# One-hot products in place of scattered writes for the experts' table, and a new order of the first norms

## What was changed

Each row's place is split into its tile `hif` and its position in the tile `lof`. Before, the place was turned into an address, and 32 indirect DMAs wrote the row numbers into a table in DRAM, which was cleared at the start and read back into `gidx`. Now VectorE makes, for each 128 rows, a 128x128 one-hot matrix of `lof` and two sets of 39 columns that are non-zero where `hif` is the tile (one holds the number of the 128-row block, one the row within it), and TensorE multiplies them; four blocks are summed in a PSUM bank, and VectorE adds the eight sums. h0 is written over xn in its own buffer, so that the eight stores wait for no buffer and the router doesn't wait for the stores. The second group's and the third group's moments and first norm statistics stand in the first weave, and the projections of unit 1 behind the turns of group 1. `experts(0)` takes stages 1 to 6 instead of 2 to 7, the second weights are loaded in stage 7 instead of 8, and `experts(1)` takes stages 8 to 13 (33 steps each, the rest in the last) instead of 9 to 13 (39 each). The loads of each expert's first weights wait for the buffer of the batch with its number instead of for all of them.

```diff
...
 GROUPS = ((0,), (1, 2, 3), (4, 5, 6, 7))
-OUT = (3, 3, 2)
 GROUP = {_b: _i for _i, _g in enumerate(GROUPS) for _b in _g}
...
     u = UNITS0
     for _ in chain(e.moments_of(0), e.guess(0), e.ones(0, 2), e.turns(0)):
         pass
-    weave(e, chain(e.project_unit(u[0]), steps(4), e.project_unit(u[1]), e.affinities(0), steps(24)),
-          chain(e.moments_of(1), e.ones(2, 4), e.guess(1), steps(4), e.turns(1)))
-    weave(e, e.maxp(u[0]), chain(e.moments_of(2), e.guess(2), steps(4), e.turns(2)),
-          chain(steps(14), e.twices(0), e.twices(1)), e.bias2())
+    weave(e, chain(steps(4), e.project_unit(u[0]), steps(20)),
+          chain(e.moments_of(1), e.guess(1), e.moments_of(2), e.guess(2), e.ones(2, 4), e.affinities(0)))
+    weave(e, chain(steps(10), e.maxp(u[0])),
+          chain(e.turns(1), e.project_unit(u[1]), e.turns(2)),
+          chain(steps(30), e.twices(0), e.twices(1)), e.bias2())
     w0 = e.weights(0)
     first, second = e.experts(0), e.experts(1)
     for i in range(16):
...
         if i < NB:
             lanes.append(e.base(i))
         if i == 0:
-            lanes += [chain(e.twices(2), e.route()), chain(steps(12), take(w0, 6))]
-        if i == 1:
-            lanes += [e.scatter(), w0]
-        if 2 <= i < 8:
-            lanes.append(take(first, 39 if i < 7 else 80))
-        if i == 8:
+            lanes += [chain(e.route(), e.places()), chain(e.twices(2), w0)]
+        if 1 <= i < 7:
+            lanes.append(take(first, 39 if i < 6 else 80))
+        if i == 7:
             lanes.append(e.weights(1))
-        if 9 <= i < 14:
-            lanes.append(take(second, 39 if i < 13 else 80))
+        if 8 <= i < 14:
+            lanes.append(take(second, 33 if i < 13 else 80))
         if i == 14:
             e.arrivals_begin()
             lanes.append(chain(e.gathers(0), e.gathers(1), e.joined(0), e.joined(1)))
...
         self.maskq = NM[:, 0:256].bitcast(BF)
         self.identb, self.maskk = NM[:, 256:320].bitcast(BF), NM[:, 320:384].bitcast(BF)
         self.xn = [NM[:, i * 1024:(i + 1) * 1024].rearrange("p (k n) -> p k n", k=4) for i in range(2)]
-        self.h0b = [NM[:, i * 1024:i * 1024 + 1024].rearrange("p (k n) -> p k n", k=4) for i in range(3)]
         self.cT = NM[:, 2048:3076].rearrange("p (c n) -> p c n", c=2)
         self.xTb = sb("xTb", [128, 2, 512])
         self.xT0[0] = self.xTb
...
         self.on0 = self.on[:, :].rearrange("p (r d) -> p r d", r=16)
         self.sts = sb("sts", [128, NT, 6])
 
+        self.h0b = self.xn0
+
         self.ks = nc.dram_tensor("ks", (16, 128, 3, 512), BF).ap()
         self.h0d = nc.dram_tensor("h0d", (4096, 256), F32).ap()
         self.ysd = nc.dram_tensor("ysd", (TM * 128, 256), F32).ap()
-        self.idd = nc.dram_tensor("idd", (TM * 128, 1), I32).ap()
         self.xTd = nc.dram_tensor("xTd", (NB, 128, 2, 512), F32).ap()
         self.hTd = nc.dram_tensor("hTd", (TM, 128, 2, 128), F32).ap()
...
         self.tri, self.onesf = NM[:, 2048:2176], NM[:, 2176:2304]
         self.io8 = sb("io8", [128, NE])
         self.ioT = sb("ioT", [128, TM])
-        self.tok = sb("tok", [128, NT], I32)
-        self.z39 = sb("z39", [128, TM], I32)
+        self.pf = sb("pf", [128, 1])
+        self.io128 = NM[:, 2920:3048]
+        nmb = NM[:, :].bitcast(BF)
+        self.hot = [nmb[:, 4816 + i * 512:5328 + i * 512].rearrange("p (t n) -> p t n", t=4) for i in range(2)]
+        self.col = nmb[:, 0:NT * 2 * TM].rearrange("p (t n) -> p t n", t=NT)
+        self.sums, self.toks = NM[:, 1248:1248 + 2 * TM], NM[:, 1328:1328 + TM]
         self.amax = NM[:, 2344:2376]
         self.alpha = sb("alpha", [128, NT])
         self.eq, self.oh, self.wi = room(0), room(1), room(2)
...
         self.nu0 = sem("nu0")
         self.xn_done = sem("xn_done")
         self.d_xT, self.d_xl = [sem(f"d_xT{b}") for b in range(NB)], sem("d_xl")
-        self.h0_done, self.d_h0 = sem("h0_done"), [sem(f"d_h0{i}") for i in range(3)]
+        self.h0_done, self.d_h0 = sem("h0_done"), [sem(f"d_h0{b}") for b in range(NB)]
 
         self.xT_mm, self.xT_done = sem("xT_mm"), sem("xT_done")
         self.x_base = sem("x_base")
...
     def routing(self):
         return steps(46)
 
-    def scatter(self):
-        return steps(32)
+    def places(self):
+
+        self.hot_columns()
+        yield
+        banks = []
+        for c in range(NT // 4 + 1):
+            if c < NT // 4:
+                banks.append(self.bank())
+                self.hot_rows(c)
+                self.place(c, banks[c])
+            if c:
+                self.sum_up(c - 1, banks[c - 1])
+            yield
+            yield
+
+    def hot_columns(self): pass
+    def hot_rows(self, c): pass
+    def place(self, c, i): pass
+    def sum_up(self, c, i): pass
 
     def experts(self, p):
...
         self.nc.tensor.matmul(M[:, 0:256], m.tri, ohf, start=True, stop=True)
         self.nc.tensor.matmul(M[:, 256:512], m.onesf, ohf, start=True, stop=True).then_inc(s.count_mm, 1)
         yield from steps(38)
+
+    def place(self, c, i):
+        e, m, s = self.e, self.m, self.s
+        M = self.mbank(i, s.place_sum, c + 1)
+        e.wait_ge(s.hot_done, c + 1)
+        for t in range(4):
+            x = self.nc.tensor.matmul(M[:, 0:2 * TM], m.hot[c % 2][:, t, :], m.col[:, 4 * c + t, :],
+                                      start=(t == 0), stop=(t == 3))
+        x.then_inc(s.place_mm, 1)
 
     def experts_begin(self, p):
         e, s = self.e, self.s
...
             return t[:, 0:NE].rearrange("p (o e) -> p o e", o=1)
 
         e.wait_ge(s.af_done, NB)
-        for i, n in enumerate(OUT):
-            e.wait_ge(s.d_h0[i], 16 * n)
         v.tensor_reduce(m.amax, m.AF[:, :, :], AX.X, ALU.max).then_inc(s.amax, 1)
         yield
         yield
...
         mark(v.tensor_copy(m.lof, m.lo7))
         yield
         a = mark(v.tensor_copy(m.hif, m.hi7))
-        yield
-        e.wait_ge(s.v_own, a)
-        a = mark(v.scalar_tensor_tensor(out=m.lof, in0=m.lof, scalar=float(TM), in1=m.hif,
-                                        op0=ALU.mult, op1=ALU.add))
-        yield
-        e.wait_ge(s.v_own, a)
-        v.tensor_copy(m.sidx[:, :], m.lof).then_inc(s.idx, 1)
+        self.parted = a
         yield
         a = mark(v.tensor_tensor(m.tcm[:, :, :], over_t(ends).to_broadcast(s39),
                                  m.ioT[:, :].rearrange("p (t o) -> p t o", o=1).to_broadcast(s39), ALU.is_le))
...
         a = mark(v.tensor_scalar(m.own[:, :], m.texf[0:72, :], m.pidf[0:72, 0:1], None, ALU.is_equal))
         e.wait_ge(s.v_own, a)
         v.tensor_copy(m.texp[:, :], m.texf).then_inc(s.tex, 1)
+
+    def hot_columns(self):
+
+        e, m, s, v = self.e, self.m, self.s, self.nc.vector
+        shape = [128, NT, TM]
+        e.wait_ge(s.v_own, self.parted)
+        e.wait_ge(s.consts, 6)
+        a = self.mark(v.tensor_tensor(
+            m.col[:, :, TM:2 * TM], m.ioT[:, :].rearrange("p (o n) -> p o n", o=1).to_broadcast(shape),
+            m.hif.rearrange("p (t o) -> p t o", o=1).to_broadcast(shape), ALU.is_equal))
+        e.wait_ge(s.v_own, a)
+        a = self.mark(v.tensor_tensor(
+            m.col[:, :, 0:TM], m.col[:, :, TM:2 * TM],
+            m.ioT[:, 0:NT].rearrange("p (t o) -> p t o", o=1).to_broadcast(shape), ALU.mult))
+        e.wait_ge(s.v_own, a)
+        self.col = self.mark(v.tensor_scalar(m.col[:, :, TM:2 * TM], m.col[:, :, TM:2 * TM], m.pf[:, 0:1], None, ALU.mult))
+
+    def hot_rows(self, c):
+        e, m, s = self.e, self.m, self.s
+        shape = [128, 4, 128]
+        e.wait_ge(s.io128, 1)
+        e.wait_ge(s.v_own, self.col)
+        if c >= 2:
+            e.wait_ge(s.place_mm, c - 1)
+        self.nc.vector.tensor_tensor(
+            m.hot[c % 2], m.io128.rearrange("p (o n) -> p o n", o=1).to_broadcast(shape),
+            m.lof[:, 4 * c:4 * c + 4].rearrange("p (t o) -> p t o", o=1).to_broadcast(shape),
+            ALU.is_equal).then_inc(s.hot_done, 1)
+
+    def sum_up(self, c, i):
+        e, m, s, v = self.e, self.m, self.s, self.nc.vector
+        M = m.MB[i][:, 0:2 * TM]
+        e.wait_ge(s.place_mm, c + 1)
+        e.wait_ge(s.place_sum, c)
+        if c == 0:
+            v.tensor_copy(m.sums, M).then_inc(s.place_sum, 1)
+        else:
+            v.tensor_tensor(m.sums, m.sums, M, ALU.add).then_inc(s.place_sum, 1)
+        if c == NT // 4 - 1:
+            e.wait_ge(s.place_sum, c + 1)
+            a = self.mark(v.scalar_tensor_tensor(out=m.toks, in0=m.sums[:, 0:TM], scalar=128.0,
+                                                 in1=m.sums[:, TM:2 * TM], op0=ALU.mult, op1=ALU.add))
+            e.wait_ge(s.v_own, a)
+            v.tensor_copy(m.gidx[:, :], m.toks).then_inc(s.idx, 1)
 
     def head(self, t, i):
         nc, e, m, s = self.nc, self.e, self.m, self.s
...
         e, m, s, t = self.e, self.m, self.s, 4 * b + k
         e.wait_ge(s.rstd0[1], GROUP[b] + 1)
-        if b >= 3:
-            e.wait_ge(s.d_h0[b % 3], 16 * (b // 3))
```

(55 more changed lines are left out.)

## The program it belongs to

```python
xn = _layernorm(x)                       # x: 8 batches x 512 rows x 256, float32
x = x + attention0(xn) + experts(xn)     # 16 heads of 16; 8 experts, 1024 hidden
xn = _layernorm(x)
x = x + causal_conv_attention(xn) + low_rank_ffn(xn)
...
# experts(xn), on the 4096 rows
aff = x @ centroids.T
assign = jnp.argmax(aff, axis=1)
order = jnp.argsort(assign)
xs, es = x[order], assign[order]
alpha = jax.nn.sigmoid(jnp.take_along_axis(aff[order], es[:, None], axis=1))
for e in range(8):
    h = _layernorm(xs, ln_g[e], ln_b[e])
    h = jax.nn.relu(h @ w1[e].T + b1[e])
    ye = xs + h @ w2[e].T + b2[e]
    y = y + jnp.where((es == e)[:, None], ye, 0.0)
out = (alpha * y + (1.0 - alpha) * xs)[argsort(order)]
```

## Where the time went without the edit

| | |
|---|---|
| median of 3 runs | 2061.16 us (2057.3 to 2063.21) |
| profiled execution, its own time | 2059.64 us |
| span of its profile | 2057.8 us |
| mean granted TensorE clock | 0.941 of full speed |
| busy | PE 1825.2 us (89%), PE weight load 902.2 (44%), DVE 1246.9 (61%), ACT 1021.4 (50%), POOL 363.7 (18%) |
| chain of work that ended last, by engine | PE 59%, DVE 14%, DMA 9%, SPq 6%, issue 5%, POOL 4%, ACT 3% |

### Profiler output for the unedited kernel

The page is one execution under the profiler, slowest core; times in us unless marked ns, Lnnn a source line. Parts: engine busy times, 40 slices in busy tenths (PEclk is TensorE's granted clock), DMA queues, the critical chain, the costliest instruction groups (busy, mean ns, idle before and its releaser), DMA issues.

```text
span 2057.8 us, 31869 instructions
## 1 busy us (share of the span) xinstructions
PE 1825.2 (89%) x10777; PEld 902.2 (44%) x10777; DVE 1246.9 (61%) x3779; ACT 1021.4 (50%) x2048; POOL 363.7 (18%) x555
## 2 busy tenths in 40 slices
PE   3668599999988999998789898999999999999987
PEld 2442155555533454552234344444445454444434
DVE  4647455555554444446554586867677777677763
ACT  1144356555544555554544354545454555555444
POOL 3212511222101121222353210101010111111000
PEclk8567799999999999998999999999999999999998
DMA  8145434334346433441312254535445555545430
GB/s 163 61 134 122 107 74 83 80 78 86 75 121 149 69 56 50 78 68 30 95 31 39 39 79 63 79 65 73 71 59 80 71 81 72 71 71 74 64 48 22
DMA packets 145968, 155.87 MB, mean 76 GB/s; under 512 B 26008, under 2 KB 132784, under 8 KB 145808
## 3 DMA queue, kind: packets, MB, share of 16 engines
q1 hardware_dynamic: 123872, 114.75, 33.6%
q0 software_dynamic: 10048, 14.44, 4.0%
q10 hardware_dynamic: 11888, 24.64, 3.9%
HBM read 55.95 MB, written 33.72 MB: 44 GB/s over the span
## 4 chain that ended last, share of the span: by engine, by line
PE 59%; DVE 14%; DMA 9%; SPq 6%; issue 5%; POOL 4%; ACT 3%; POOLq 0%; DVEq 0%; ACTq 0%
PE p_PV L1085 10%; PE p_S L1068 8%; SPq L2215 6%; DMA t_R<-t_msp 5%; PE p_Ma L1278 4%; PE p_S L1029 4%; PE p_S L1012 4%; PE p_Mb L1135 4%; PE p_S L1158 3%; DVE p_S L1452 3%; DVE t_mx L1438 2%; PE p_Ma L1301 2%; PE p_S L1072 1%; POOL idd L2112 1%; PE p_S L1135 1%
## 5 line engine op out<-in xcount | busy, mean ns | idle before, releaser
L1876 ACT ACTIVATE t_R<-p_S 128x512 f32<-128x512 f32 (+1 forms) x1216 | 683.4, 578 | 621.9 <-PE p_S L1072 419.0
L1452 DVE CUSTOM_DVE_ANT_0 p_S<-p_S,t_NM 128x128 f32<-128x128 f32 x1008 | 476.7, 513 | 219.4 <-PE p_S L1029 211.8
L1068 PE MATMUL p_S<-t_R 99*128 99x512 bf16 (+3 forms) x1536 | 479.2, 335 | 44.2 <-DMA t_R<-t_msp 21.9
L1438 DVE TENSOR_REDUCE t_mx<-p_S 128x1 f32<-128x512 f32 x512 | 346.2, 685 | 254.4 <-PE p_S L1012 252.8
L1085 PE MATMUL p_PV<-t_R 128*17 128x512 f32 (+3 forms) x3072 | 334.2, 508 | 3.3 <-DVE t_O L1482 2.2
L1029 PE MATMUL p_S<-t_R 96*128 96x128 bf16 x1008 | 256.6, 306 | 17.4 <-DMA t_R<-t_spl 9.7
L1012 PE MATMUL p_S<-t_R 96*128 96x512 bf16 x512 | 208.4, 411 | 34.6 <-DVE t_mx L1438 33.3
L1068 PEld LDWEIGHTS p_S<-t_R 99*128 99x128 bf16 x1536 | 151.7, 99 | 178.1 <-ACT t_R L1876 65.2
L2083 POOL CAST t_spl<-t_rr 128x512 bf16<-128x512 f32 x80 | 49.0, 613 | 899.1 <-DVE t_rr L1410 899.1
L1072 PE MATMUL p_S<-t_NM 128*128 128x128 bf16 x1024 | 200.2, 221 | 0.0
L1029 PEld LDWEIGHTS p_S<-t_R 96*128 96x128 bf16 x1008 | 81.3, 98 | 186.2 <-DVE t_mx L1452 86.0
(11 more groups left out here) (257 smaller groups left out, 2193.2 us busy)
## 6 DMA issues: line engine op xcount, KB each, us to landing
t_R<-t_spl SPq DMA_DIRECT2D x480, 128.0 KB, 5.1
t_R<-in_w ACTq DMA_DIRECT2D x32, 512.0 KB, 6.5
t_R<-ks SPq DMA_DIRECT2D x96, 128.0 KB, 4.6
ks<-t_spl SPq DMA_DIRECT2D x16, 384.0 KB, 7.1
hTd<-t_NM SPq DMA_DIRECT2D x39, 128.0 KB, 2.3
ysd<-t_NM SPq DMA_DIRECT2D x39, 128.0 KB, 1.7
t_NM<-hTd SPq DMA_DIRECT2D x39, 128.0 KB, 2.2
ysd<-t_NM POOLq DMA_DIRECT2D x39, 128.0 KB, 3.1
```

The source lines that it names most:

```text
L1068: t = self.nc.tensor.matmul(bank[:, z, :], ka[0:99, h, kb * 128:(kb + 1) * 128], qa[0:99, h, n0:512], start=True, stop=not u.causal)
L1438: nc.vector.tensor_reduce(m.mx[:, g, 4 * j + qb:4 * j + qb + 1], m.S1[s1_bank(k)][:, :], AX.X, ALU.max).then_inc(s.s1_read, 1)
L1452: x = nc.vector.tensor_tensor_reduce(out=sc, in0=sc, in1=m.maskq[:, 512 - n:512], scale=1.0, scalar=NEG, op0=ALU.add, op1=ALU.max, accum_o ...
L1876: nc.scalar.activation(m.P1X[kb][j0 // per] if u.causal else m.P[p % 2][:, j0:j0 + per, :], m.s2_bank(k)[:, 0:per * n].rearrange("p (j n) ...
```

## Timing with the edit

The edit saved 1.6% of the run time.

The changed kernel takes 2028.53 us (median of 4 runs, 2020.16 to 2029.01), the kernel before 2059.23 us beside it (4 runs). The ratio is 0.9843 with a 95% interval of 0.9808 to 0.9878: shorter by 1.6%, about 31 us, which is clear of the noise and under 2%. The forecast was 2023 us, between 2002 and 2044.

The account below looks back on a forecast made before the run. TensorE, busy at full clock past 250 us, was taken as the bound, so time won earlier carries through. Gains of 30 - 4 + 12 = 38 us from 2061 gave 2023 us, between 2002 and 2044.

Parts of the forecast that it names:

- The front, estimated at 12 us: Before stage 0, window 66 to 124 us: earlier norm statistics let turns and unit 1's projections run beside the maxima, gaining 12 us.
- its case against the change: Stages 0 and 1: experts begin no earlier, and the second weave grows by 8 us, giving 2069 us; slower had chance 0.03.
- The table, estimated at 26 us: From 124 to 241 us: 87 us in place of 117, so 30 us less, with 4 taken off for the weights.
- 4 off for the weights: Stage 1: loading 8 MB of weights could keep the experts waiting, so 4 us were taken off the gain.
- The 27 us: Stage 1: filled by experts, it costs only its own TensorE work at full clock, 32.91 x 0.82, about 27 us.
- The 60 us for stage 0: Stage 0, router and table included, stays a unit without experts and was put at 60 us.
- 5.5 us for eight one-hot tiles and about 5 us for the columns: Stage 0: time added by building the table, priced by the 0.68 us of a 128x512 reduction.
- The wait for the stores of h0: Stage 0: this wait, 6.1 us seen by VectorE, would be lost, shortening the stage.
- The second unit is filled by experts: Stage 1, the second unit from 124 us on: experts fill it, so it costs only about 27 us.

## Afterwards

### Why the prediction came out right, and where its steps were off

The main cause of the 31 us is that TensorE no longer stands still for the experts' table (with the new order in front of stage 0 alone it still waited 17.5 us for the first fetch, in the changed kernel it doesn't), and that stage 0 begins 12.8 us earlier. With the new order alone the kernel took 2045.4 us against 2057.6, 12.2 us less; with the table and its schedule alone 2038.7 us, 18.9 us less. By these medians they add up to the whole. The forecast of 38 us was 12 for the front and 26 for the table.

**The front, estimated at 12 us: 12.2 measured.** The reading was that in the second weave, from 66 to 124 us, neither TensorE (38.9 of 58 us) nor VectorE (38.9) was full, so that with earlier norm statistics turns, projections and maxima would run closer. They do: from the first maximum to stage 0 TensorE was busy 67% of the time (38.0 of 57.1 us) and is now busy 80% (52.95 of 65.9 us). But that stretch didn't get shorter. The maxima begin at 45.6 us instead of 67.2, as unit 1's projections have left the first weave, and the way from there to stage 0 grew by 8.8 us, which the forecast had only in its case against the change. The size of 12 was an estimate without a sum, and that it met 12.2 is in part luck. Later slices show TensorE nearly always busy, and nothing of the gain was lost.

**The table, estimated at 26 us: 18.9 to 19.4 measured.** This is the mis-sized term. The forecast took the 117 us from 124 to 241 us, gave 60 to stage 0 and 27 to stage 1, and took 4 off for the weights. In the changed kernel stage 0 took 67.3 us with a wait of 4.3 us for the weights in it, so 63.0 without it, and unit 1's work cost 30.8 us: 37.9 us as a stage without experts, less the 7.1 us that the changed kernel is faster from there to the second layer. 117 - 67.3 - 30.8 leaves 18.9.

The 27 us were priced too low by the clock. They are 32.91 us of TensorE's work from 186 to 241 us times the mean granted clock of that window, 0.82. The window holds two different stretches (the kernel before):

```profile
186.00:224.00 38.00, 32.41 (x155) 9.13 (x153) 28.31 (x57) 21.31 (x38) 28.58 (x30) 0.96 0.79 181
224.00:241.00 17.00, 0.50 (x4) 0.27 (x3) 0.95 (x3) 1.08 (x2) 9.68 (x10) 0.53 0.16 44
```

Nearly all of the work was done at 0.96, and the low clock belongs to the wait, in which there was no work to speed up. 32.41 x 0.96 is 31 us, as measured with the work filled by experts (30.8).

The 60 us for stage 0 don't follow from the terms beside them: 62 us before (124 to 186), less 6.1 for the stores' wait, plus 10.5 for VectorE's new work, is 66. Both terms were also too small. Four kernels show it, all with the new front and with the experts in the old stages; they differ in how the table is made and in whether the router stands behind the second norms and the stores of h0 (late) or in front (early). With the late router ten of the sixteen loads of weights stand in stage 1, with the early one all stand in stage 0; the first kernel still has three buffers for h0. "Second layer" is where it begins in the profiled execution, in us:

| table | router | stage 0 | stage 1 | stage 2 | second layer | median |
|---|---|---|---|---|---|---|
| scattered writes (in stage 1) | late | 58.6 | 37.7 | 75.7 | 1159.4 | 2045.4 |
| products | late | 71.2 | 37.8 | 59.1 | 1158.7 | 2041.2 |
| scattered writes (from stage 0) | early | 47.2 | 63.9 | 61.2 | 1160.1 | 2037.3 |
| products | early | 59.9 | 37.9 | 59.0 | 1142.4 | 2026.0 |

**"5.5 us for eight one-hot tiles and about 5 us for the columns".** The tiles were 5.5 us of VectorE and the columns 3.6, with 1.6 us for the sums. What the products cost stage 0 is more than this busy time: 12.6 us with the late router and 12.7 with the early one.

**The wait for the stores of h0**, put at 6 us. The early router, which doesn't wait for them, made stage 0 shorter by 11.3 us with products and by 11.4 with writes. How much of it is the stores, the second norms or the weights' loads, which moved with the router, is not shown. So the two terms nearly cancel, and stage 0 is 59.9 us against 58.6: the 60 was met where the experts are late, though neither term had its size.

**"The second unit is filled by experts": this happened and paid nothing that shows.** With the experts kept in their old stages the kernel took 2026.0 us (2019.9 to 2030.8), no slower than the changed kernel's 2028.5 (2020.2 to 2029.0). Experts in stage 1 need their weights there, and stage 0 is 67.3 us long instead of 59.9. Of these 7.4 us TensorE's wait for the weights is 4.3, close to the 4 us that the forecast took off; the other 3.1 us were not traced to a cause. They use up the 7.1 us won afterwards.

**Why products and not merely an early table, and why not products alone.** With products and the late router, stage 2 lost its wait, but stage 0 paid 12.6 us for it, and the second layer began only 0.7 us earlier than with the new front alone (at stage 3 it was 4.8 us ahead; where 4.1 us of that went in the later stages was not found). With the writes moved into stage 0 behind the early router, the table was whole before it was wanted, and the second layer began no earlier either (1160.1 us). Together they gave 17.0 us there. The writes occupy GpSimd for 40 us (from 147.7 to 188 us), and the bf16 split of the next projections stands behind them: VectorE waited 22.7 us for it, TensorE 22.5, and stage 1 took 63.9 us instead of 37.9, of which stage 0 gave back 12.7. With writes and experts in the new stages the kernel took 2041.3 us. So the scattered writes cost in two ways, by the time at which the table is ready and by what stands behind them in GpSimd's order, and moving them only changed one into the other. The times of whole runs say this less sharply than the stages: the ratios to the kernel before are 0.9895 (0.987 to 0.9921) with early writes and 0.9857 (0.9827 to 0.9887) with products, and these intervals overlap a little.

The Trainium skill, "DMA: Bandwidth & Descriptors", section "SWDGE vs HWDGE vs iDMA", says that DMAs issued from GpSimd, direct and indirect, have their descriptors computed by software on GpSimd itself. The trace is in keeping with it: each write shows as 0.96 us of GpSimd, and 0.30 us more pass until the next begins.

What stays open: the medians put the kernel with early scattered writes and late experts 8 us ahead of the one with the new front alone, while their profiled executions stand level at stage 3 (285.9 and 285.1 us) and at the second layer (1160.1 and 1159.4 us), and end 2.3 us apart. Where those 8 us lie, if they are real, was not found.

### What to carry to other kernels

Look for the wait that an added unit of work meets, and size the term by it: the one wait of 16.5 to 17.5 us gave 19, where a clock-weighted sum of busy time promised 26. A mean clock over a window with a hole in it prices the work too low; weight each stretch by its own clock. Work on the path of a stage can cost more than its busy time (12.6 us for some 11 us of VectorE). Small indirect DMAs cost the issuing engine's time and everything behind them in program order. Building a table of a few thousand entries by one-hot products avoids that, but here it paid only together with an earlier start of the chain that feeds it. Work moved into an earlier stage pays only if its own inputs (here 8 MB of weights) are there too.

### What the runs showed of the hardware

A one-hot tile from two broadcast f32 operands (TENSOR_TENSOR, 128x512, bf16 out) took 682 ns, as long as the reduction of a 128x512 f32 tile in PSUM (684 ns). On 128x1248 elements TENSOR_TENSOR (a bf16 operand and a broadcast f32 one, bf16 out) took 1462 ns and TENSOR_SCALAR, bf16 in and out, 570 ns, 2.6 times less for as many elements. The Trainium skill, "VectorE: DVE Perf Modes", section "The perf-mode tier table (the rule you actually need)", has tensor_scalar on bf16 in SBUF at the 4x mode, and tensor_tensor at 2x on bf16 and 1x on fp32. The two rows agree with that order, at a factor of 2.6.

Products of 128x128 with 78 columns show as about 220 ns each while the granted clock of the stage was 0.73. They overlap, so that all 32 kept TensorE busy for 2.8 us, and four in a row took 0.29 to 0.42 us; at the first of them it waited 5.0 us for VectorE.
